# Mamba and attention in one kernel: a new order of GpSimd's state tiles, early loads for attention, both ends of the Mamba stage reordered, the queries' exponential behind x

### Which function is being tuned?

```python
# layer 0
ada = silu(c) @ ada_w.T + ada_b                     # shift, scale, gate
xn = layernorm(x) * (1 + scale) + shift
x_in, z = split(xn @ in_proj_w.T)                   # pieces XI and Z
u = silu(causal_conv(x_in, 4 taps) + conv_b)        # CV
dt_r, B, C = split(u @ x_proj_w.T)                  # XP
dt = softplus(dt_r @ dt_proj_w.T + dt_proj_b)       # DT
def step(h, inp):                                   # 128 positions
    dA = exp(dt_t[:, :, None] * A)
    h = h * dA + (dt_t * u_t)[:, :, None] * B_t[:, None, :]
    y = einsum('bdn,bn->bd', h, C_t)
    return h, y
y = (ys + u * D_param) * silu(z)
x = x + gate[:, None, :] * (y @ out_proj_w.T)       # O
# layer 1
xn = layernorm(x)
q, k, v = xn @ Wq + bq, xn @ Wk + bk, xn @ Wv + bv  # k: -inf, v: 0 where masked
q = softmax(q over the head's 32); k = softmax(k over positions)
y = q @ (k^T v)                                     # per head
h = layernorm(y) * (1 + scale2) + shift2
out = x + silu(h) @ film_out_W + film_out_b
```

### What does the change do?

- The state tiles `hS` get their numbers from a table, `S_SLOT`, over the 16 G pairs of a group: 0 1 2 0, 2 0 1 2, 0 1 2 0, 2 0 1 2 instead of 0 1 2 0, 1 2 0 1, 2 0 1 2, 0 1 2 0. The distance back to the last user is 2, 3 or 5 in place of 3, and 1 or 4 over the group's end. The pairs themselves (`KINDS`) stay as they were.
- The tiles of `in_proj`'s weights, x_in and xnF are shared with attention. When the last Z product is done, the Mamba stage loads attention's four weights and its first group into them; attention's own block then loads only biases, columns and the head mask.
- First pass: group 1's XN and XI go to the end of it (`LAST`), and its CV to the first pass of the loop (`HEAD`). XP waits for each part of u by itself.
- Last pass: parts 0 to 5 of both output products O of the last group are issued one pass earlier; O waits for each quarter of yzF by itself.
- Attention: the second half of the queries' exponential is done in the next turn, behind ScalarE's copy of the normalised x (xnF).

```diff
-def slot_free(i, ring, n):
-
-    if i >= ring:
-        return i - ring + 1
-    return max(k for k in range(n) if k % ring == i) + 1 - n
-
-
-
-
-
-KINDS = "GGDGDGDD"
-D_PAIRS = [p for p, kind in enumerate(KINDS) if kind == "D"]
-G_PAIRS = [p for p, kind in enumerate(KINDS) if kind == "G"]
-ND, NGP = len(D_PAIRS), len(G_PAIRS)
-D_ACC = [8, 11, 15, 17]
-G_ACC = [7, 10, 14, 17]
+def slot_free(i, table):
+
+    n = len(table)
+    return next(k for k in range(i - 1, i - 1 - n, -1) if table[k % n] == table[i]) + 1
+
+
+
+
+
+KINDS = ["GGDGDGDD"] * 4
+D_PAIRS = [[p for p, kind in enumerate(kinds) if kind == "D"] for kinds in KINDS]
+G_PAIRS = [[p for p, kind in enumerate(kinds) if kind == "G"] for kinds in KINDS]
+
+D_BASE = [sum(len(D_PAIRS[i]) for i in range(j)) for j in range(5)]
+G_BASE = [sum(len(G_PAIRS[i]) for i in range(j)) for j in range(5)]
+ND, NGP = D_BASE[4], G_BASE[4]
+D_ACC = {4: [8, 11, 15, 17], 5: [6, 10, 11, 15, 17]}
+G_ACC = {4: [7, 10, 14, 17], 3: [7, 12, 17]}
...
+LAST = [
+    ("XN", 0, 2, [62]),
+    ("XN", 1, 2, [62]),
+    ("XI", 0, 2, [62, 62, 63, 63]),
+    ("XI", 1, 2, [63, 63, 63, 63]),
+]
...
+HEAD = [
+    ("CV", 0, 1, [6, 6, 7, 7]),
+]
...
+C_SLOT = [i % C_RING for i in range(ND)]
+
+S_SLOT = [(G_BASE[j] + i + sum(j >= at for at in (1, 3)[:-NGP % S_RING])) % S_RING for j in range(4) for i in range(len(G_PAIRS[j]))]
...
-    x_in = sb("x_in", [P, GB, D])
+    x_in = shared["tile0"][:, :].rearrange("p (b d) -> p b d", b=GB)
...
-    xnF = [sb(f"xnF{i}", [P, KD, GT]) for i in range(2)]
+    xnF = [shared[f"tile{i + 1}"][:, :].rearrange("p (k t) -> p k t", k=KD) for i in range(2)]
...
     def side_at(at):
 
+        if at == -1:
+            return [(kind, j, d, slots) for kind, j, d, slots in SIDE if d == 1] + LAST
+        if at == 0:
+            return sorted(HEAD + [(kind, j, d, slots) for kind, j, d, slots in SIDE if inside(at, d)], key=lambda e: e[3][0])
         return [(kind, j, d, slots) for kind, j, d, slots in SIDE if inside(at, d)]
...
+            if at == NG:
+                wk, wv, wq, wo, x0, o_in, g_in = tiles_of(shared)
+                sp_wait(sp, filled["Z"], NG * 4)
+                for w, name in ((wk, "Wk"), (wv, "Wv"), (wq, "Wq"), (wo, "Wo")):
+                    sp.dma_start(w, io[name].rearrange("(k p) n -> p k n", p=P)).then_inc(weights_in, 16)
+                for b in range(GB):
+                    sp_wait(sp, o_stored[b], 16)
+                load_group(sp, io, o_in, g_in, x0, 0, first_in)
...
-                if part == 0:
-                    wait(pe, yzf_done, own * 4 + 4)
+                if part % 2 == 0:
+                    wait(pe, yzf_done, own * 4 + (part // 2 + 1))
...
             elif kind == "XP":
+                wait(pe, u_done, own * 4 + (part + 1))
...
-                        if q == slots[part]:
+                        if q == slots[part] and not (at == NG and part < 6):
...
+                if at == NG - 1:
+
+                    for c, (kind, j, d, slots) in enumerate(side_at(NG)):
+                        for part in range(6):
+                            if q == 50 + 2 * part + c:
+                                if part == 0:
+                                    old = earlier(BANKS, c, NG, g + 1, side_at)
+                                    wait(pe, EMPTIED[old[0]], nth(*old))
+                                piece(kind, j, bank[(side_base[NG] + c) % BANKS], part, g + 1 + d, (NG + d) % 2)
...
-            wait(dve, yD_done, g * 4 * ND + slot_free(i, C_RING, 4 * ND))
-            dve.tensor_tensor(hC[i % C_RING][:, :, :, :], dA[:, k:k + 2, :, :],
+            wait(dve, yD_done, g * ND + slot_free(i, C_SLOT))
+            dve.tensor_tensor(hC[C_SLOT[i]][:, :, :, :], dA[:, k:k + 2, :, :],
...
-                        i = j * NGP + G_PAIRS.index(p)
+                        i = G_BASE[j] + G_PAIRS[j].index(p)
                         if half == 0:
-                            wait(dve, yP_done, g * 4 * NGP + slot_free(i, S_RING, 4 * NGP))
-                        out = hS[i % S_RING][:, half, :, :]
+                            wait(dve, yP_done, g * NGP + slot_free(i, S_SLOT))
+                        out = hS[S_SLOT[i]][:, half, :, :]
...
+def tiles_of(shared):
+
+    w = [shared["weights"][:, :, i * D:(i + 1) * D] for i in range(4)]
+    return w + [shared[f"tile{i}"][:, :].rearrange("p (b d) -> p b d", b=GB) for i in range(3)]
+
+
+def load_group(sp, io, o_in, g_in, x0, sg, loaded):
+
+    sp.dma_start(o_in, io["o"][bass.ds(sg * GB, GB), :, :].rearrange("b t d -> t b d")).then_inc(loaded, 16)
+    sp.dma_start(g_in, io["gate"][bass.ds(sg * GB, GB), :].partition_broadcast(P)).then_inc(loaded, 16)
+    sp.dma_start(x0, io["x"][bass.ds(sg * GB, GB), :, :].rearrange("b t d -> t b d")).then_inc(loaded, 16)
...
-    wk, wv, wq, wo = (sb(n, [P, KD, D]) for n in ("wk", "wv", "wq", "wo"))
+    wk, wv, wq, wo, x0, o_in, g_in = tiles_of(shared)
...
         def load_weights():
-            for w, name in ((wk, "Wk"), (wv, "Wv"), (wq, "Wq"), (wo, "Wo")):
-                sp.dma_start(w[:, :, :], io[name].rearrange("(k p) n -> p k n", p=P)).then_inc(s["w_in"], 16)
+            for n, name in enumerate(("n_g", "n_b", "bk")):
+                sp.dma_start(cols[:, n, :], io[name]).then_inc(s["w_in"], 16)
             for t, name in ((bv, "bv"), (bq, "bq"), (bo, "bo")):
                 sp.dma_start(t[:, :], io[name].partition_broadcast(P)).then_inc(s["w_in"], 16)
-            for n, name in enumerate(("n_g", "n_b", "bk")):
-                sp.dma_start(cols[:, n, :], io[name]).then_inc(s["w_in"], 16)
             sp.dma_start(heads[:, :], io["heads"]).then_inc(s["w_in"], 16)
-
-        def load_x(sg):
-            sp.dma_start(o_in[:, :, :], io["o"][bass.ds(sg * GB, GB), :, :].rearrange("b t d -> t b d")).then_inc(s["x_loaded"], 16)
-            sp.dma_start(g_in[:, :, :], io["gate"][bass.ds(sg * GB, GB), :].partition_broadcast(P)).then_inc(s["x_loaded"], 16)
-            sp.dma_start(x0[:, :, :], io["x"][bass.ds(sg * GB, GB), :, :].rearrange("b t d -> t b d")).then_inc(s["x_loaded"], 16)
...
+        def exp_queries(gq, b):
+
+            wait(act, s["qsub_done"], gq * 2 + (b + 1))
+            act.activation(q[:, b, :], q[:, b, :], ACT.Exp).then_inc(s["qe_done"], 1)
...
+            if B:
+                exp_queries(g, 1)
...
-                def exp_queries(b):
-                    wait(act, s["qsub_done"], a * 2 + (b + 1))
-                    act.activation(q[:, b, :], q[:, b, :], ACT.Exp).then_inc(s["qe_done"], 1)
-
                 def keep_keys(b):
                     wait(act, f["ET"], a * 2 + (b + 1))
                     wait(act, f["AT"], g * 2 + (b + 1))
                     act.activation(kT[:, b, :], banks[0][b][:, :], ACT.Copy).then_inc(s["kT_done"], 1)
 
-                exp_queries(0)
+                exp_queries(a, 0)
                 keep_keys(0)
                 keep_keys(1)
-                exp_queries(1)
...
-                wait(gps, s["x_loaded"], sg * 48 + 48)
+                if isinstance(g, int) and g == -2:
+                    gps.wait_ge(first_in, 48)
+                else:
+                    wait(gps, s["x_loaded"], sg * 48)
```

More of the change, by code:

```diff
@@ L102, with mamba @@
 S_RING = 3
+C_SLOT = [i % C_RING for i in range(ND)]
+S_SLOT = [(G_BASE[j] + i + sum(j >= at for at in (1, 3)[:-NGP % S_RING])) % S_RING for j in range(4) for i in range(len(G_PAIRS[j]))]
 PAIRS = UNITS // 2
 FAR = 1e30
-def mamba(nc, ctx, NG, W, C, io):
+def mamba(nc, ctx, NG, W, C, io, shared, weights_in, first_in):
     def sb(name, shape, dt=F32):
@@ L204, in bank_freed @@
         j, p = old // NST, old % NST // 2
-        if KINDS[p] == "D":
-            wait(eng, hcD_done, go * 4 * ND + (j * ND + D_PAIRS.index(p) + 1))
+        if KINDS[j][p] == "D":
+            wait(eng, hcD_done, go * ND + (D_BASE[j] + D_PAIRS[j].index(p) + 1))
         else:
@@ L229, in load_c @@
         def load_c(sp, g, k):
-            sp_wait(sp, hcD_done, g * 4 * ND - ND + sum(i <= 2 * k + 1 for i in D_PAIRS))
-            sp_wait(sp, hcP_done, g * 4 * NGP - NGP + sum(i <= 2 * k + 1 for i in G_PAIRS))
+            sp_wait(sp, hcD_done, g * ND - ND + D_BASE[3] + sum(i <= 2 * k + 1 for i in D_PAIRS[3]))
+            sp_wait(sp, hcP_done, g * NGP - NGP + G_BASE[3] + sum(i <= 2 * k + 1 for i in G_PAIRS[3]))
             sp.dma_start(bc[:, 1, 4 * k:4 * k + 4, :],
@@ L281, in vector_pair @@
         def vector_pair(g, j, m):
-            i = j * ND + m
-            wait(pe, hcD_done, g * 4 * ND + (i + 1))
-            accumulate(hC[i % C_RING]).then_inc(yD_done, 1)
+            i = D_BASE[j] + m
+            wait(pe, hcD_done, g * ND + (i + 1))
+            accumulate(hC[C_SLOT[i]]).then_inc(yD_done, 1)
         def gpsimd_pair(g, j, m):
-            i = j * NGP + m
-            wait(pe, hcP_done, g * 4 * NGP + (i + 1))
-            accumulate(hS[i % S_RING]).then_inc(yP_done, 1)
+            i = G_BASE[j] + m
+            wait(pe, hcP_done, g * NGP + (i + 1))
```

(60 more changed lines are left out.)

### Where does the old version spend its time?

The page is one execution under the profiler, slowest core; times in us unless marked ns, Lnnn a source line. Parts: engine busy times, 40 slices in busy tenths (PEclk is TensorE's granted clock), DMA queues, the critical chain, the costliest instruction groups (busy, mean ns, idle before and its releaser), DMA issues. The chain is left out here.

```text
span 4975.0 us, 74942 instructions
## 1 busy us (share of the span) xinstructions
PE 4419.1 (89%) x21856; PEld 3161.0 (64%) x21856; DVE 4137.6 (83%) x5011; ACT 3129.7 (63%) x7557; POOL 4010.7 (81%) x1861
## 2 busy tenths in 40 slices
PE   7898888888898989888888888898976999999998
PEld 4666666666666666666666666666654666565664
DVE  2999999999999999999999999999993656566664
ACT  2777777777777777777777777777761333333332
POOL 0999999999999999999999999999992333334332
PEclk9999999999999999999999999999988999999999
DMA  5111111111111111111111111111103323222221
GB/s 193 39 43 46 43 46 43 44 52 52 62 46 44 46 44 46 44 43 44 54 57 58 43 44 46 44 46 43 43 35 112 101 84 100 84 100 79 97 87 45
DMA packets 121581, 301.58 MB, mean 61 GB/s; under 512 B 15394, under 2 KB 20770, under 8 KB 120675
## 3 DMA queue, kind: packets, MB, share of 16 engines
q1 hardware_dynamic: 121186, 296.91, 17.6%
HBM read 245.35 MB, written 51.51 MB: 60 GB/s over the span
## 5 line engine op out<-in xcount | busy, mean ns | idle before, releaser
L635 POOL TENSOR_TENSOR dbu<-du,bc 128x1024 f32<-128x1024 f32 x1024 | 2406.8, 2383 | 111.2 <-DVE du L573 111.2
L396 ACT ACTIVATE dA<-dt,c_A 128x256 f32<-128x256 f32 x4096 | 1753.5, 467 | 524.4 <-DVE hC L539 392.4
L602 DVE TENSOR_TENSOR_SCAN hS<-dA,dbu 128x512 f32<-128x512 f32 x1024 | 1205.4, 1208 | 176.1 <-PE Y L277 123.6
L646 POOL TENSOR_TENSOR hS<-hS,bc 128x1024 f32<-128x1024 f32 x512 | 1220.0, 2383 | 62.7 <-DVE hS L602 62.7
L602 DVE TENSOR_TENSOR_SCAN dA<-dA,dbu 128x512 f32<-128x512 f32 x1024 | 1208.5, 1212 | 20.8 <-ACT dA L396 15.0
L277 PEld LDWEIGHTS Y<-c_ident,hC 128*128 128x128 f32 x4096 | 481.0, 144 | 284.6 <-DVE hC L539 190.2
L277 PE MATMUL Y<-c_ident,hC 128*128 128x128 f32 x4096 | 556.2, 280 | 116.1 <-DVE hC L539 112.1
L539 DVE TENSOR_TENSOR hC<-dA,bc 128x1024 f32<-128x1024 f32 x512 | 627.0, 1225 | 22.4 <-DVE dA L602 5.7
L318 PE MATMUL side<-c_in_w,xnF 128*128 128x512 f32 x1024 | 509.1, 621 | 94.0 <-DVE u L565 55.5
L277 PE MATMUL Y<-c_ident,hS 128*128 128x128 f32 x4096 | 548.9, 278 | 16.1 <-POOL hS L646 16.1
L335 PE MATMUL side<-xnF,c_in_w 128*128 128x256 f32 x2048 | 491.4, 384 | 73.8 <-DVE zs L560 49.1
(11 more groups left out here) (125 smaller groups left out, 5668.5 us busy)
## 6 DMA issues: line engine op xcount, KB each, us to landing
bc<-b_scratch SPq DMA_DIRECT2D x256, 512.0 KB, 3.8
x_in<-in_x SPq DMA_DIRECT2D x32, 512.0 KB, 5.2
o_scratch<-oS SPq DMA_DIRECT2D x64, 256.0 KB, 2.0
p_o_in<-o_scratch SPq DMA_DIRECT2D x32, 512.0 KB, 4.8
p_g_in<-gate_scratch SPq DMA_DIRECT2D x32, 512.0 KB, 5.8
p_x<-in_x SPq DMA_DIRECT2D x32, 512.0 KB, 6.4
x_scratch<-p_x_in SPq DMA_DIRECT2D x32, 512.0 KB, 3.2
p_xr<-x_scratch SPq DMA_DIRECT2D x32, 512.0 KB, 6.8
```

The source lines that it names most:

```text
L396: last = act.activation(dA[:, q % A_RING, e, :], dt[j % 2][:, e, :], ACT.Exp, scale=C["A"][:, 2 * j + e, n:n + 1])
L602: dve.tensor_tensor_scan(out.rearrange("p e t -> p (e t)"), dA[:, q % A_RING, :, :].rearrange("p e t -> p (e t)"), dbu[(q // 2) % B_RING][ ...
L635: gps.tensor_tensor(dbu[p % B_RING][:, :, :, :], du[j % 2][:, :, :].unsqueeze(1).broadcast_to([P, 2, 2, GT]), bc[:, 0, n:n + 2, :].unsquee ...
L646: gps.tensor_tensor(h, h, bc[:, 1, n:n + 2, :].unsqueeze(2).broadcast_to([P, 2, 2, GT]), ALU.mult).then_inc(hcP_done, 1)
```

### How fast was the old version?

| | us |
|---|---|
| time, median of 3 runs (4974.64 to 4975.75) | 4975.43 |
| the profiled execution's own time | 4976.74 |
| its span | 4975.0 |
| busy over the span: PE / DVE / ACT / POOL | 4419.1 / 4137.6 / 3129.7 / 4010.7 |
| 1000 to 3000 (Mamba): PE / DVE / ACT / POOL | 1775.55 / 1871.97 / 1488.84 / 1959.05 |
| 3750 to 3800 (the seam): PE / DVE / ACT / POOL | 16.47 / 4.67 / 4.91 / 7.33 |
| 4000 to 4700 (attention): PE / DVE / ACT / POOL | 681.82 / 427.56 / 255.08 / 270.84 |

### What was predicted before the run?

GpSimd was taken to set the Mamba stage's pace (busy 1959 of 2000 us); savings of 55 + 23 + 7 + 2 = 87 us took 4975.4 to 4888 us, range 4868 to 4915.

### Faster or slower?

New time over old: 0.9818, so faster.

The changed kernel takes 4884.94 us (median, 4884.00 to 4887.18) against 4975.59 us before (4974.64 to 4978.05) measured beside it: a ratio of 0.9818, 95% interval [0.9801, 0.9835], so 90.7 us less. The profiled execution took 4885.56 us with a span of 4883.8 us.

The account below looks back on a forecast made before the run.

Parts of the forecast that it names:

- the largest term: Mamba loop: GpSimd's readout waits through state tile 0's reuse over the loop's jump, 62.7 us in all; 55 us taken back.
- the Mamba stage, head and loop together: Mamba stage: 55 us from GpSimd's waits in the loop and 7 us from its earlier start, 62 us in all.
- The other side I named: Second G pair of second and fourth quarters: 2 us GpSimd stalls in 64 places would cost 128 us, giving 5016 us; doubted.
- The seam between the stages: Between the last y and GpSimd's start in attention: 10 us from output products and 13 from loads, 23 us together.
- output products moved ahead: After the last y: two output products take 14 us; three quarters of them move ahead of it, saving 10 us.
- weights loaded early: Attention's load, first issue to GpSimd's start: 21 us falls to an estimated 8 with biases and small columns left, saving 13.
- a low clock: At the seam: the two output products were said to take 14 us after the last y, at a low clock.
- the exponential's move: Attention: removes TensorE's 0.95 us per group, but GpSimd waits 10 us for x and hF has no slack: 2 us in all.
- The head: Kernel start, GpSimd 111.2 us late: step product ahead of group 1's normalisation, earlier x_proj and first decays save 7 us.

### Why was the prediction right, and which of its terms were not?

The forecast was 4888 us (4868 to 4915), faster with a chance of 0.95; it took 4884.94. The direction, the range and the largest term held, but the sum fits better than its terms. By the traces attention gave 13.8 us more than forecast, and the Mamba stage, head and loop together, 9.7 us less (52.3 in place of 62). That the two misses offset each other to within 4 us is luck.

**The main cause: one state tile was written again too soon.** GpSimd sets the pace of the Mamba stage. In the old kernel the last of the 16 GpSimd pairs of a group and the first of the next had the same tile, so VectorE's scan could not start before TensorE had read it, and at the loop's jump GpSimd's readout stood behind that scan: 58.6 us in 14 waits of GpSimd between 200 and 3660 us. In the changed kernel it is 7.8 us in 17. With the tile numbering alone put back, the changed kernel took 4937.4 us instead of 4884.9, so the numbering is worth 52 of the 91 us. I had forecast 55, from a sum of 62.7 us of which 4.1 is a wait in the first group and none of the jump's. One jump of the kernel before:

```profile
1136.93 3.78 PE L318 MATMUL side<-c_in_w,xnF 128*128 128x512 f32 x4 [2.91 <-issue]
...
1142.21 1.29 PE L277 MATMUL Y<-c_ident,hS 128*128 128x128 f32 x8
...
1143.54 1.22 DVE L602 TENSOR_TENSOR_SCAN hS<-dA,dbu 128x512 f32<-128x512 f32 x1 [7.15 <-PE Y L277]
...
1146.74 2.36 POOL L646 TENSOR_TENSOR hS<-hS,bc 128x1024 f32<-128x1024 f32 x1 [5.00 <-DVE hS L602]
```

and the same place in the changed kernel:

```profile
1122.05 3.77 PE L346 MATMUL side<-sh_weights,sh_tile 128*128 128x512 f32 x4 [3.50 <-issue]
...
1122.91 1.22 DVE L638 TENSOR_TENSOR_SCAN hS<-dA,dbu 128x512 f32<-128x512 f32 x1 [2.00 <-ACT dA L432]
...
1127.92 2.35 POOL L682 TENSOR_TENSOR hS<-hS,bc 128x1024 f32<-128x1024 f32 x1
```

TensorE's own pause behind the jump, which made the old reuse late, is still there (38.5 us in 13 before, 42.1 us in 13 after), but GpSimd's readout no longer waits for it.

**The other side I named did not come.** I feared that the second GpSimd pair of the second and fourth quarters, which now takes a tile that TensorE reads only one unit earlier, would stall GpSimd by 2 us in 64 places. All its waits for scans from 200 to 3660 us are 7.8 us. Where a tile comes back at once, it can cost: with the one immediate reuse moved from the group's end to the start of the third quarter, away from any jump, the kernel took 4966.0 us, 81 more. Before that run I held that the loss needs the jump too; that was wrong. At a group's end inside a turn of the loop VectorE waits 2.06 us for TensorE and GpSimd's next readout has no wait; with the reuse in the third quarter VectorE waits the same 2.06 us and GpSimd's waits sum to 78.0 us in 80.

**The seam between the stages was sized well.** I forecast 10 us for output products moved ahead and 13 for weights loaded early; no run put these parts back alone, but the traces show 10.3 (17.90 to 7.57 us from the last copy of y to attention's first issue) and 12.8 (21.01 to 8.22 us from there to GpSimd's start). One reading was wrong: I put the output products at a low clock. The granted clock was 1.00 from 3746 to 3760 us, while they ran (32 matmuls in 13.97 us), and the 0.66 from 3750 to 3800 is the mean of a stretch in which TensorE worked for only 16.47 us. The size of the step did not depend on it. The bias loads land sooner too, without the weights ahead of them: the one of bv took 4.5 us from issue to landing after, 11.9 before.

**The step that failed most is attention.** I said that the exponential's move would save 2 us in all, because a loop through GpSimd and the transfer of x feeds hF to TensorE with no slack. The attention stage got 15.8 us shorter by the traces; with the exponential alone put back the kernel took 4899.7 us, 14.7 more, and the period went back from 35.46 to 36.00 us. I had taken a wait of the weight load (0.3 us a turn) for proof that the loop was tight. But the weight loads of these products stand 0.24 us apart also where nothing is waited for, so nearly all of the 0.3 is that spacing, and the matmul had no wait for hF at all between 4000 and 4700 us. A wait of a weight load was no proof. What counts is the matmul. Before, and then after:

```profile
4408.20 2.48 POOL L1094 TENSOR_TENSOR p_hF<-p_hp,p_ht 128x512 f32<-128x512 f32 x2
...
4409.82 3.60 PE L785 MATMUL pair<-p_wo,p_hF 128*128 128x512 f32 x8
```

```profile
4394.66 2.49 POOL L1140 TENSOR_TENSOR p_hF<-p_hp,p_ht 128x512 f32<-128x512 f32 x2
...
4395.97 3.70 PE L826 MATMUL pair<-sh_weights,p_hF 128*128 128x512 f32 x8
```

Before, the product started 0.4 us after hF's first half was there (half of the 2.48 us from 4408.20 on), and 0.7 us after it one turn later. After, hF's half is there at 4395.9 and the product starts at 4395.97. The slack of that loop was the gain, 0.54 us a turn, and TensorE's 0.95 us was the bound on it. Now the product waits for hF, and this loop sets the period.

**The head was oversized.** I forecast 7 us, mostly from putting the next group's normalisation behind the step product. GpSimd did start 3.0 us earlier (113.79 to 110.82), but then waited 5.1 us within the first group where it had waited 4.1, so that its ninth readout came 1.8 us earlier. With the old order of that pass put back the kernel took 4881.1 us, no more than with the new one, and the same readout came 2.4 us earlier than in the kernel before. The moved work lands between the first decays and the next: ScalarE does the first four from 109.69 us on, then has two copies of the next group's XI product to do, for which it waits 4.98 and 2.85 us, and goes on with the decays only at 123.08 us (in the kernel before it starts them at 122.56). TensorE does that product after 7.04 us without work, at a granted clock of 0.50 from 113.5 to 117 us, and takes 9.02 us for it in place of 7.14. I had added the two gains and left this out.

The store of x (512 KB) takes 3.2 us from issue to landing in the trace, before and after. The Trainium skill, SBUF — State Buffer, section The DMA setup-cost knee, gives about 2 us plus bytes over 436 GB/s, an estimate of 3.2 us for this size. The store agrees; the reload of x, of the same size, takes 6.7 us, with three other loads issued just ahead of it. The loop that now bounds attention holds only the reload. It does not wait for that turn's store, whose group it does not read: it is issued at 4420.90 us, 2.8 us behind the store's issue at 4418.14. It stands behind the store in SyncE's order, and SyncE waits 9.1 us a turn for GpSimd's p_x_in before it issues either. What the reload itself needs is that its tile is free: the store of the output of the group before, from that same tile, was issued at 4407.40 us; an output store takes 3.0 us. Whether the period falls when the reload is issued ahead of the store was not run.

### What carries over to other kernels?

A ring of n buffers taken in turn, whose users in one group leave a remainder of one when divided by n (here 16 users, 3 buffers), has a seam where a buffer comes back at once: list the distance to the last user at every place, the wrap included, and put the short ones where the writer has slack, not where its side work is dense or an engine has just jumped. Before calling a second loop tight, look for the time between its result and the matmul that takes it, not at a wait of the weight load. And when work is moved out of a critical stretch, price the place where it is put.

### What did the runs show of the hardware that I had not expected?

TensorE issues no matmul for about 3 us at the loop's jump: 38.5 us in 13 waits named "issue" ahead of the first Z product in the kernel before, 42.1 us in 13 in the changed one, up to 3.8 us each. The first four matmuls behind it then take up to 3.78 us where four take 1.88 us elsewhere in the stage. The granted clock from 1137 to 1140.6 us, behind one such gap of 2.91 us in the kernel before, was 0.50, which is the lower of the two levels (1.2 GHz); from 1131 to 1133 us, ahead of it, it was 1.00. So a jump costs TensorE the gap and, in these four matmuls alone, close to 2 us more. The Trainium skill, Advanced Engine Details and Errata, section Control Flow Timing, has about 51 ns for a branch and 108 ns for a compare and branch. The trace shows nearly thirty times the latter between the last matmul ahead of this jump and the first behind it, and the measured gap is what to plan with here. What TensorE does in that time these traces do not show.
